# Two decoder layers over 16 sequences: last-layer weight loads, constant arithmetic and later sequences' loads put elsewhere in the head of the program

## What was changed

The nine loads of the last layer's weights (`w_f`) are issued after the broadcast of sequence 0's gate weights, and no longer with the other late weights. Casts of constants, the even/odd biases, squares and the sigmoid of the gates leave the block `pre`: VectorE does them after its first transpose, ScalarE does the exponential first in its second block, and semaphores `const_sb` and `gate_exp0` guard them. In SyncE's table `A2 lq` and `A1 lx` stand ahead of `M0 ws`.

```diff
 HEAD_SP = """
-A0 lq | A0 lc | A1 lq | A0 lx | A1 lc | M0 ws | M0 wb | A2 lq | A1 lx | A2 lc | A3 lq | A2 lx | C0 lm | C1 lm | M1 ws
+A0 lq | A0 lc | A1 lq | A0 lx | A1 lc | A2 lq | A1 lx | M0 ws | M0 wb | A2 lc | A3 lq | A2 lx | C0 lm | C1 lm | M1 ws
...
-        pre_dve, pre_act = [sem(f"pre_{n}") for n in ("dve", "act")]
+        gate_exp0, const_sb = sem("gate_exp0"), sem("const_sb")
...
                 nc.vector.memset(C.vb[:, :, :], 1.0)
-                dve.wait_ge(w_c, 16 * 6)
-                nc.vector.tensor_copy(ident_b[:, :], ident)
-                nc.vector.tensor_copy(mask_b[:, :], mask[:, :])
-                nc.vector.tensor_scalar(bq0_eo[:, 0, :], bqk0[:, 0:KC], even, None, ALU.mult)
-                nc.vector.tensor_scalar(bq0_eo[:, 1, :], bqk0[:, 0:KC], odd, None, ALU.mult)
-                nc.vector.tensor_tensor(simsq[:, :, :], simn[:, :, :], simn[:, :, :], ALU.mult)
-                dve.wait_ge(pre_act, 1)
-                nc.vector.tensor_scalar(sig[:, :], sig[:, :], 1.0, None, ALU.add).then_inc(pre_dve, 1)
-                dve.wait_ge(pre_dve, 1)
-                nc.vector.reciprocal(sig[:, :], sig[:, :])
...
                 load(bv0, b_v0)
-                act.wait_ge(w_c, 16 * 6)
-                nc.scalar.activation(sig[:, :], sig[:, :], ACT.Exp, scale=-1.0).then_inc(pre_act, 1)
...
+                def last_weights():
                     load(wgu[:, :, :], f_gu.rearrange("(c p) n -> p c n", p=P), w_f)
                     load(wd[:, 0:FC - 1, :], f_d[0:(FC - 1) * P, :].rearrange("(c p) n -> p c n", p=P), w_f)
...
                         load(M.wbc[:, g, :], gate[G * g:G * g + G, :].rearrange("e t -> (e t)").unsqueeze(0).broadcast_to([P, BANK]), M.w_ld[g // 2])
+                    if M.turn == 0:
+                        last_weights()
...
                     if A.turn == 0:
+                        pe.wait_ge(w_c, 16 * 6)
                         for c in range(KC):
                             nc.tensor.transpose(b[:, D + c * P:D + (c + 1) * P], bv0[:, c * P:(c + 1) * P], ident)
...
+                        pe.wait_ge(const_sb, 2)
                         for c in range(KC):
                             nc.tensor.matmul(b[:, D:D + E0], ones, simsq[:, c, :], start=(c == 0), stop=(c == KC - 1))
...
+                def gate_exp():
+                    act.wait_ge(w_c, 16 * 6)
+                    nc.scalar.activation(sig[:, :], sig[:, :], ACT.Exp, scale=-1.0).then_inc(gate_exp0, 1)
...
                     act.wait_ge(A.q_ps, nth(A.q_ps, 1))
-                    if A.turn:
+                    if A.turn == 0:
+                        act.wait_ge(const_sb, 1)
+                    else:
                         act.wait_ge(A.y_sb, nth(A.y_sb, 0))
...
+                def constants():
+                    dve.wait_ge(w_c, 16 * 6)
+                    nc.vector.tensor_scalar(bq0_eo[:, 0, :], bqk0[:, 0:KC], even, None, ALU.mult)
+                    nc.vector.tensor_scalar(bq0_eo[:, 1, :], bqk0[:, 0:KC], odd, None, ALU.mult).then_inc(const_sb, 1)
+                    nc.vector.tensor_copy(ident_b[:, :], ident)
+                    nc.vector.tensor_copy(mask_b[:, :], mask[:, :])
+                    nc.vector.tensor_tensor(simsq[:, :, :], simn[:, :, :], simn[:, :, :], ALU.mult).then_inc(const_sb, 1)
+                    dve.wait_ge(gate_exp0, 1)
+                    then(nc.vector.tensor_scalar(sig[:, :], sig[:, :], 1.0, None, ALU.add))
+                    then(nc.vector.reciprocal(sig[:, :], sig[:, :]))
...
                     nc.vector.transpose(flat(A.xT), A.xq[:, :]).then_inc(A.xT0_sb, 1)
+                    if A.turn == 0:
+                        constants()
```

More of the change, by code:

```diff
@@ L1090, in _ @@
                 }
+                gate_exp()
                 for stage, turn, step, part in periods(HEAD_ACT, ORDER_ACT, TAIL_ACT):
```

## What the kernel has to compute

```python
x = _layernorm(x + attn0(x))                 # 16 causal heads of 16, weights [768, 256], bias
x = _layernorm(x + xattn0(x, ctx, ctx))      # causal attention, no projections
x = _layernorm(x + ffn0(x))                  # gates over 16 experts mix q, k, v and o projections of width 128
x = _layernorm(x + attn1(x))                 # 16 query heads, 4 key/value heads
x = _layernorm(x + xattn1(x, ctx, ctx, m))   # linear attention with feature maps
x = _layernorm(x + ffn1(x))                  # 704 wide, 8 low-rank experts, two chosen

# the gates in ffn0
logits = l2norm(x, -1) @ l2norm(sim_matrix, 0) - sigmoid(gates)
w = softmax over the positive relu(logits) (two experts where none is positive)
q = sum_e w[:, e] * (x @ q_proj[e])          # k and v likewise
```

## Baseline

| what | value |
| --- | --- |
| time, median of 3 runs | 1296.45 us (1296.32 to 1302.03) |
| profiled execution, its time | 1299.34 us |
| its span | 1297.4 us |
| TensorE busy, share of the span | 1203.9 us, 93% |
| VectorE / ScalarE / GpSimd busy | 992.9 / 675.8 / 459.8 us |
| mean granted TensorE clock (1 is full) | 0.963 |
| granted clock in 9 to 30, 30 to 55, 55 to 67, 67 to 80, 80 to 100 us | 0.76, 0.66, 0.57, 0.61, 1.00 |
| TensorE busy in 55 to 67 us, in 67 to 80 us | 7.14, 4.78 us |
| nine loads of last-layer weights | issued from 55.60 to 64.60 us |
| eight quadrant requests for sequence 2 | 2.63 and 2.98 us on SyncE's queue, from 71.75 us |
| one quadrant of x, issue to landing (median, first 130 us) | 2.7 us |
| TensorE's wait before the first product with expert weights | 8.3 us |
| GpSimd's wait for the first gate weights | 19.1 us |

### Profiler output for the unedited kernel

The page is one execution under the profiler, slowest core; times in us unless marked ns, Lnnn a source line. Parts: engine busy times, 40 slices in busy tenths (PEclk is TensorE's granted clock), DMA queues, the critical chain, the costliest instruction groups (busy, mean ns, idle before and its releaser), DMA issues.

```text
span 1297.4 us, 25580 instructions
## 1 busy us (share of the span) xinstructions
PE 1203.9 (93%) x9194; PEld 911.2 (70%) x9194; DVE 992.9 (77%) x2210; ACT 675.8 (52%) x2495; POOL 459.8 (35%) x581
## 2 busy tenths in 40 slices
PE   4577999999999999999999999999999999999967
PEld 3445687686868677786868677686867768676855
DVE  5445778788988878787997878888897777886443
ACT  3323448364655647364555747364655736454442
POOL 0133324334343434433343533433442442434312
PEclk8588899999999999999999999999999999999988
DMA  6830100010010101010010101010010101001000
GB/s 214 265 97 1 34 17 34 17 38 2 17 38 17 38 17 39 11 45 2 17 38 18 38 17 38 7 41 8 17 38 17 39 3 37 8 1 38 5 1 9
DMA packets 69758, 44.75 MB, mean 34 GB/s; under 512 B 47233, under 2 KB 59521, under 8 KB 69633
## 3 DMA queue, kind: packets, MB, share of 16 engines
q1 hardware_dynamic: 68640, 42.80, 11.4%
q10 hardware_dynamic: 992, 0.31, 0.1%
HBM read 40.87 MB, written 2.23 MB: 33 GB/s over the span
## 4 chain that ended last, share of the span: by engine, by line
PE 73%; DVE 12%; ACT 8%; issue 4%; POOL 1%; DMA 1%; SPq 0%; DVEq 0%; POOLq 0%; ACTq 0%
PE ps L724 23%; PE ps L590 7%; PE ps L596 6%; ACT a_probs L972 6%; PE ps L892 6%; PE ps L882 6%; PE ps L625 3%; PE ps L902 3%; DVE probsT L1228 3%; PE ps L606 3%; PE ps L905 3%; PE ps L581 3%; PE ps L752 2%; PE ps L782 2%; DVE b_xT L1372 2%
## 5 line engine op out<-in xcount | busy, mean ns | idle before, releaser
L724 PE MATMUL ps<-wmoe,m_wx 128*128 128x384 f32 x1024 | 346.2, 492 | 11.5 <-issue 8.3
L724 PEld LDWEIGHTS ps<-wmoe,m_wx 128*128 128x128 f32 x1024 | 192.5, 192 | 139.6 <-issue 18.1
L972 ACT ACTIVATE a_probs<-a_probs,a_nmax 128x128 f32<-128x128 f32 x512 | 197.7, 388 | 63.4 <-DVE a_nmax L1208 63.4
L1137 POOL TENSOR_TENSOR m_wx<-m_wbc,m_xT 128x512 f32<-128x512 f32 x128 | 162.4, 1274 | 187.0 <-PE ps L724 140.9
L1228 DVE STREAM_TRANSPOSE probsT<-a_probs 32x512 f32<-32x512 f32 x300 | 210.3, 701 | 8.4 <-ACT a_probs L972 4.2
L1159 POOL TENSOR_TENSOR f_gu<-f_gu 128x384 f32<-128x384 f32 x96 | 94.0, 1001 | 120.6 <-ACT f_gu L1056 120.1
L752 PE MATMUL ps<-wmo,m_wbc 128*128 128x256 f32 x512 | 118.7, 386 | 1.8 <-POOL m_wbc L1144 1.8
L752 PEld LDWEIGHTS ps<-wmo,m_wbc 128*128 128x128 f32 x512 | 97.0, 192 | 16.6 <-issue 2.0
L1228 DVE STREAM_TRANSPOSE probsT<-b_probs 32x512 f32<-32x512 f32 x150 | 104.9, 699 | 2.1
L1106 POOL TENSOR_TENSOR a_ve<-a_mv,eps 128x1 f32<-128x1 f32 x32 | 6.2, 194 | 275.8 <-DVE a_mv L1194 275.8
L1001 ACT ACTIVATE m_qkv<-ps 128x128 f32<-128x128 f32 x16 | 4.4, 277 | 187.5 <-PE ps L724 187.5
(11 more groups left out here) (246 smaller groups left out, 2207.6 us busy)
## 6 DMA issues: line engine op xcount, KB each, us to landing
m_wbc<-gate_weights SPq DMA_DIRECT2D x64, 256.0 KB, 3.8
wmoe<-in_moe_qkv SPq DMA_DIRECT2D x8, 768.0 KB, 10.6
a_xq<-in_x SPq DMA_DIRECT2D x64, 32.0 KB, 2.2
a_cq<-in_ctx SPq DMA_DIRECT2D x64, 32.0 KB, 2.2
a_xin<-in_x SPq DMA_DIRECT2D x16, 128.0 KB, 2.3
a_cx<-in_ctx SPq DMA_DIRECT2D x16, 128.0 KB, 2.0
wmo<-in_moe_o SPq DMA_DIRECT2D x1, 2048.0 KB, 21.1
out<-f_res SPq DMA_DIRECT2D x16, 128.0 KB, 4.1
```

What stands on the lines that cost most here:

```text
L724: mm = nc.tensor.matmul(b[:, 0:3 * H0], M.wx[:, n % RING, j * P:(j + 1) * P], wmoe[:, c, G * g + j, :], start=(n == 0 and j == 0), stop=(n ...
L972: a = nc.scalar.activation(p, p, ACT.Exp, bias=S.nmax[:, 4 * j + n:4 * j + n + 1], accum_out=S.rsum[:, h:h + 1])
L1137: nc.gpsimd.tensor_tensor(M.wx[:, n % RING, :].rearrange("p (j t) -> p j t", j=G), M.wbc[:, g, :].rearrange("p (j t) -> p j t", j=G), M.xT ...
```

## Expected

It took TensorE to bound the kernel from about 100 us on, and to wait for data in the first 75 us. Gains of 8.7 us (start included) and 0.5 us of clock gave 1287.2 us, range 1283.5 to 1291.

## On the chip

Run time went down by 0.67%.

The changed kernel takes 1288.98 us (median of 6 runs, 1287.06 to 1289.71), the kernel before beside it 1296.78 us. The ratio is 0.9933 with a 95% interval of 0.9915 to 0.9950: faster by 0.67%, about 8.7 us (the interval is 6.5 to 11.0 us, and the two medians differ by 7.8 us). One execution of the kernel before took 1774.13 us; the ratio goes by the fast ones alone and leaves it out. So spans are read here for where things happen, and the ratio for how much it is.

A forecast was written before the change was run, and what follows sets the result against it.

The forecast's parts named there:

- TensorE's first product with the expert weights: After the first gate weights: TensorE's start moves from 75.2 to 66.5 us, 8.7 us gained in all, the start included.
- the early requests for the third sequence: SyncE's table, ahead of the gate weights' store: reached at 51.7 us, taking 6.2 us together with one for x.
- The store of the gate weights: At the first gate weights: out near 58 us, lands in 3 us, 3.9 to first product, 1.4 to TensorE: 66.5.
- The start: First transpose, after the barrier: waits only for x, until about 6.7 us instead of 8.98; 2.3 us gained.
- SyncE's stream: SyncE's requests after the barrier: move up by 3.9 us, so context isn't late.
- The clock: Granted clock, 0.6 around the first expert products: fewer pauses may let it rise sooner, counted as 0.5 us.
- Carried to the end: After the first 75 us: every later stage follows in TensorE's order, so what is saved should last to the end.
- The rival that the repeated periods would give it back: Following softmax chains: some hundred nanoseconds lost in each of 11 periods, near 1299 us; 0.20 for within 0.5%.
- more than nine tenths of every slice: From about 100 us on: TensorE is busy for this share of each slice and bounds the kernel.

## Afterwards

### Why the prediction was right

It forecast 1287.2 us (1283.5 to 1291) and a gain of about 9.2 us: 8.7 us at TensorE's first product with the expert weights, and 0.5 us of clock. Measured were 1288.98 us and a ratio of 0.9933 (0.9915 to 0.9950), some 8.7 us; in the traces the first product came 9.23 us sooner. The main cause is that two waits for loads both held back one step, with the work behind them done at nearly the same time (87.94 and 87.50 us), and were shortened together: TensorE's for the first sequence's gate weights, and VectorE's for the third sequence's context. Both expert products and probability transposes must precede the second sequence's sum of values, which starts at 78.16 us instead of 88.09.

**Both parts of the queue's change are needed, and each alone costs time.** With the arithmetic behind the barrier in all four cases: nothing more changed, 0.9967; the last layer's weights moved behind the gate weights as well, 1.0013; the third sequence asked for sooner as well, 0.9998; both, 0.9933. Each part alone is thus slower than the arithmetic's move without it, by intervals that don't overlap, and the sum of values starts at 88.17 and 87.90 us instead of 86.16. (Neither was tried with the arithmetic in its old place.) With the weights moved, TensorE had its gate weights without a pause, but VectorE waited 11.99 us for the context, which was still asked for behind the nine loads (3.6 MB), and the sum of values started at 88.17. With the order changed instead, VectorE was done at 79.47 and TensorE began the products only at 75.37, to end them at 87.75.

**The step that the prediction left out is VectorE's wait.** The prediction followed the wait of TensorE (8.3 us) and counted the early requests for the third sequence only as 6.2 us of SyncE's time ahead of the store. In the profile before, VectorE's transposes ended at 87.50, 0.4 us ahead of TensorE's products, so the forecast gain existed only because the change cleared that path as well. The prediction came out well because the change did so, and not because it had been reasoned: in this its number was luck. The same reading of both inputs bounds what the 2.52 us pause that is left is worth: VectorE's transposes end at 77.32, TensorE's products at 78.00, so removing the pause alone would gain some 0.7 us by this estimate; no run tried it.

**The store of the gate weights: mechanism right, two terms off in opposite directions.** The store was forecast near 58 us and went out at 58.67; it was forecast to be answered in 3 us and took 1.84; the first expert product on TensorE was forecast at 66.5 (the terms as stated, 58, 3, 3.9 and 1.4, add to 66.3) and came at 65.99. Before, with nine loads of 3.6 MB just ahead of it, the answer took 5.30 us, and with only the arithmetic moved, 5.29. Where the nine smaller loads for the next sequences (32 KB, the last 128 KB) stood between, it took 1.84 us in the changed kernel, 1.77 with the last layer's weights back in their old place and 1.75 with the arithmetic back ahead of the barrier. With the weights moved and the table not reordered it took 2.62 us (56.35 to 58.97). The Trainium skill says in "DMA: Bandwidth & Descriptors", section "Queues, rings and completion order", that each DMA engine takes the descriptors of a ring in order; by that rule, a small store issued right behind large loads waits for them, and the traces agree: 5.3 us right behind them, 1.75 to 2.6 us otherwise. The 2.62 us are not explained by it: the store was issued 3.2 us after the last load ahead of it, with the DMA engines 6% busy from 56 to 58 us.

**The start: mis-sized.** The first transpose was forecast at 6.7 us, from a median of 2.7 us for a quadrant to land; it came at 7.50. The last of the four quadrants was on its way for 4.17 us by the chain of waits (3.31 to 7.48), together with the first weights and the constants. So 1.48 us was gained there, not 2.3. SyncE's stream, however, gained 3.9 us after the barrier and still 3.3 us at the end of its other late loads (52.33 instead of 55.60), where 3.9 was counted. Moving the arithmetic alone gave 0.9967 (0.9952 to 0.9983), with the sum of values 1.93 us sooner; the queue's two parts without it gave 0.9940 (0.9919 to 0.9962), with the sum of values 4.63 us sooner; all together it came 9.93 us sooner, at 0.9933. By the times, moving the arithmetic adds little to the queue's parts (0.9940 to 0.9933); by the traces it adds 5.3 us. These intervals are too wide to say whether the parts add up, and the one profile of each also differs in when the stream of weights was through (57.35 with the queue's parts alone, against about 55.6 before).

**The clock: a small term of the right sign.** The first 32 expert products took 12.01 us instead of 12.72, 0.7 us where 0.5 was counted; with the 9.23 us at their start this makes the 9.93 us at the sum of values. The granted clock in 67 to 80 us was 0.93 instead of 0.61. The other way round, with the weights moved but not the order, TensorE paused for 6.15 and 6.42 us, and the clock of the following 80 to 100 us was 0.65 instead of 0.99; its sum of values started with the kernel before's (88.17 and 88.09), took 1.94 us instead of 1.08, and its products with the output weights, 32 alike in both, started 2.5 us later and took 9.46 us instead of 8.62. At the first output's store only 0.64 us of this was left (286.59 and 285.95 us), so the clock in the head does not account for all of the profile's 3.3 us of longer span; where the rest arose is not shown. The Trainium skill, "TensorE: Matmul & The Clock Gate", section "Part 1: The HAM clock gate", has the clock follow how busy TensorE was of late, at 1.2 or 2.4 GHz; a mean of 0.65 is a mixture of the two, and the traces agree with the direction.

**Carried to the end.** The prediction held that TensorE's order passes a head's gain on. The first output's store came 10.6 us sooner, the ninth, at 862.88 us, 10.45 us sooner, and the first of the last three, at 1208.97 us, 11.7 us sooner. The rival that the repeated periods would give it back does not show. One reading under it was wrong: TensorE was not busy in more than nine tenths of every slice from 100 us on. In the slice of 97.3 to 129.7 us it was busy for 24.6 of 32.4 us, and in the last two for 69% and 73%; pauses in the former, and a low granted clock up to 150 us (0.84 and 0.72 in 100 to 130 and 130 to 150 us), belong to the head too.

### What to carry to other kernels

Before counting a removed wait as gained, look at the other inputs of the step behind it: here a second engine was 0.4 us from being the limit, and moving large loads behind one small transfer left them ahead of another. In one engine's queue, where the small store was answered in 5.3 us behind large loads and in 1.8 us behind small ones, sort requests by when they are used, and let weights that are needed much later (here first at 188.5 us) stand behind every small transfer needed next. Arithmetic that waits for loads does not belong ahead of a barrier that the loading engine also has to pass.

### What the runs showed that was not expected

- A granted clock that differs over one stretch, 130 to 150 us, between kernels with the same matmuls in the same order: 0.72 before, 0.74 with the arithmetic moved and the table reordered, 0.79 with the arithmetic and the last layer's weights moved, 0.85 with the queue's two parts and the arithmetic in its old place, 0.91 after, 1.00 with the arithmetic alone moved. (The work in the window is shifted by up to 11 us between them.) The last took 193.4 us from the second sequence's sum of values to the first output's store, all the others 197.2 to 198.4. A shift of a few microseconds in the head can thus be followed by a change of similar size later; what decides it stays open.
- SyncE itself is held up while issuing: the first context weights' issue takes 14.51 us before and 14.47 after, with the expert weights outstanding, against 0.47 and 0.45 us for the load just ahead of it. An issue time in a busy queue is no fixed cost.
